# Column sums taken from raw x with per-pair coefficients, a second norm from sums of squares, and modulation in halves and quarters

## The chip, the cores and the metric

One Trainium2 chip, the same program on all eight cores, each with an eighth of the tokens as its own. The metric is the device time in microseconds of the slowest core. Engines are named as in the profile: PE (matmuls), PEld (its weight loads), DVE (vector), ACT (scalar), POOL (GpSimd) and SP, whose queue issues every DMA here.

## The reference

`x` is 2 x 2048 x 1024 in float32. There is no core that can skip the other cores' tokens in the first part, since the "attention" mixes the two batch entries, per feature, over scores summed over all 2048 tokens:

```
mod = (silu(c) @ wmod).reshape(2, 6, 1, 1024)        # sa, ca, ga, sb, cb, gb
ga, gb = sign(.) * maximum(abs(.), 0.25)
h = layernorm(x) * (1 + ca) + sa
q = transpose(h, (2, 0, 1))                          # feature, batch 2, token 2048
prob = softmax(einsum('lnc,lmc->lnm', q, q) / sqrt(2048))
x = x + ga * (h + msg)                               # msg = einsum('lnm,lmc->lnc', prob, q)
h = layernorm(x) * (1 + cb) + sb
x = x + gb * ((silu(h @ Wgate.T) * (h @ Wup.T)) @ Wdown.T)      # 1024 -> 2752 -> 1024
```

The 2 x 2 scores of a feature need five sums over the tokens of the normalised x: of each batch entry, of each one's square, and of the product of the two.

## The kernel before

**Sums.** Each core reads all tokens in 16 pairs (128 tokens of both batch entries, 1 MB, tiles `xt`, a ring of 8). For pair i, DVE takes `bn_stats` and `bn_aggr` (`statistics`, L473, L476), ACT the root (`root`, L346), DVE the reciprocal and the shift (`scales`, L486, L489), and both engines normalise in place: DVE entry 0 (L494), ACT entry 1 (`normalise`, L353). ACT, and POOL for five of the pairs, squares the results (`sq`), POOL multiplies the two entries (`cross`, L307). PE then sums over tokens with weights of 32 columns that hold a one in the first or second (`to_row0`, `to_row1`; `sums`, L741 and L749). Pairs 4 and 5 are the core's own: PE turns them features first, once raw (`x_f`) and once normalised (`xhat_f`).

**Modulation.** `wmod` comes in 12 parts of 2 MB, in groups of 4, 2, 4 and 2 parts: sa and ca, ga, sb and cb, gb. PE does a part in 8 x 4-pass matmuls (`modulate`, L762); ACT or DVE keeps the rows (`keep_rows`), PE turns them (`turn_rows`, L773), DVE takes them (`take`). Parts 0 to 3 come in while the sums run. The last group, gb, is done by DVE during the feed-forward part.

**Mixing.** From the sums DVE works out scores, `prob` and three coefficients for all 8 feature tiles (k) at once, the gate among them (L524 to L587). Then `x_f` is mixed: DVE adds the other entry (L596), ACT makes `scaled` (L401), POOL or DVE adds it (L314, L602). PE sums x over the features in three rounds, DVE subtracts the mean (L609), ACT squares the centred tile (`xsq`), PE sums the squares, ACT takes the root, DVE the reciprocal (L622), and PE spreads it over the partitions (`spread`, L781).

**Feed-forward.** float32 weights and activations are split in a high and a low part, so a product is three matmuls of 128 x 512. `w_hi` is cast by ACT (L414), `w_lo` subtracted by DVE (L614), for units of 8 x 128 columns in a ring of 5; a hidden tile t of 22 takes two units (gate, up), 48 matmuls. Tile 0 is begun while `x_raw`, `x_hi` and `x_lo` are still made, k by k (L864 to L876). The other tiles run from L891, and then the down projection from L917.

**Order.** Each engine runs its instructions in the order written, with semaphores counted. SP's queue is one list: x pairs, with parts 0 and 1 after pairs 7 and 12, then parts 2 to 9, then weight units. A load waits in that queue until the slot it overwrites has been read, and everything behind it waits too.

Of the kernel before, what the change touches and what calls it, by code (L numbers as in the profile page):

```python
# [19 lines left out]
P = 128  # L20
# [10 lines left out]
TURN_AHEAD = 2  # L31
XRING = 8
CROSS_RING = 4
POOL_SQUARES = (2, 5, 8, 11, 14)
CENTRED = ((0, 2), (2, 4), (4, 6), (6, 7), (7, 8))
HALF = 512
NHALF = D // HALF
NCOL = HALF // P
QP = 32
NQUARTER = P // QP  # L40
NSTAT = NQUARTER + 1
# [4 lines left out]
FIRST_G = FIRST_PART[3]  # L46
GB_SLOT = 2
AFTER_PAIR = (7, 12)
AFTER_SUM = (5, 9, 13, 15)
MAX_ROWS = max(PART_COUNTS) * NB  # L50
GB_AFTER_UNIT = 17
GB_TILES = (2, 9)
GB_ROWS, GB_KEPT, GB_TURNED, GB_TAKEN = 13, 14, 15, 16
# [3 lines left out]
W_RING = 5  # L57
NJ = NTILE // 2
# [3 lines left out]
POOL_TILES = (0, 1, 2, 4, 5, 6)  # L62
DVE_LO = (0, 2, 4, 6)
# [3 lines left out]
assert PART_COUNTS[3] * NB == NQUARTER  # L67
# [3 lines left out]
def build(nc, x, wmod, wgu, wgn, wdn, cT, eye, sel, out):  # L71
# [20 lines left out]
    sq = [sb(f"sq{n}", [D], F32, (136 + 4 * n) * K) for n in range(2 * NB)]  # L92
    cross = [sb(f"cross{r}", [D], F32, (152 + 4 * r if r < 2 else 72 + 4 * r) * K) for r in range(CROSS_RING)]
    xhat_f = sb("xhat_f", [KD, T], F32, 160 * K)
    stat_rows = sb("stat_rows", [NHALF, HALF], F32, 136 * K)
    mod_rows = [sb(f"mod_rows{g}", [HALF], F32, (142 + 2 * g) * K) for g in range(3)]
    std_f = sb("std_f", [P], F32, 148 * K)
    rstd_f = sb("rstd_f", [P], F32, 149 * K)
    sum_f = sb("sum_f", [P], F32, 150 * K)
    xd = sb("xd", [KD, T], F32, 88 * K)  # L100
    scaled = sb("scaled", [KD, T], F32, 104 * K)
    xsq = sb("xsq", [KD, T], F32, 120 * K)

    gb_sum = sb("gb_sum", [PART_COUNTS[3] * NB, HALF], F32, (88 + 36) * K)

# [16 lines left out]
    mod_rows.append(small("mod_rows3", [HALF]))  # L122
# [3 lines left out]
    sel_t = small("sel_t", [MAX_ROWS + NSTAT])  # L126
    sel_mod, sel_stat = sel_t[:, 0:MAX_ROWS], sel_t[:, MAX_ROWS:MAX_ROWS + NSTAT]
# [4 lines left out]
    mv = [small(f"mv{r}", [NB, 2]) for r in range(2)]  # L132
    std = [small(f"std{r}", [NB]) for r in range(2)]
    rstd = [small(f"rstd{r}", [NB]) for r in range(2)]
    shift = [small(f"shift{r}", [1]) for r in range(2)]
# [6 lines left out]
    gate_sign = small("gate_sign", [2, NB, KD])  # L142
# [3 lines left out]
    coef_pad = small("coef_pad", [3 * NB * KD + QP - 1])  # L146
    coef = coef_pad[:, 0:3 * NB * KD].rearrange("p (c n k) -> p c n k", c=3, n=NB)
# [10 lines left out]
    rows_set, mixed_done, x2_pool, x2_dve, x_summed = sem("rows_set"), sem("mixed_done"), sem("x2_pool"), sem("x2_dve"), sem("x_summed")  # L158
    shift_done, sum_kept, inv_done, spread_done = sem("shift_done"), sem("sum_kept"), sem("inv_done"), sem("spread_done")
    unit_set, pad_set, eps_set, silu_done = sem("unit_set"), sem("pad_set"), sem("eps_set"), sem("silu_done")  # L160
    x_loaded = [sem(f"x_loaded{r}") for r in range(XRING)]
    wm_loaded = [sem(f"wm_loaded{r}") for r in range(len(wm_at))]
    bn_done, mv_done, std_done, rstd_done = sem("bn_done"), sem("mv_done"), sem("std_done"), sem("rstd_done")
# [801 lines left out]
```

## Time and profile before

| | us |
|---|---|
| median of 3 runs | 500.41 |
| lowest, highest | 499.12, 525.46 |
| span of the profiled execution (slowest core, core 7) | 495.2 |
| spans of the eight cores | 491.3 to 495.2 |
| busy in that span: PE, PEld | 448.2, 330.0 |
| busy: DVE, ACT, POOL | 248.0, 179.7, 66.7 |

The span runs from the first to the last instruction of the slowest core; the device time lies 5.2 us above it at the median. The profile is one execution. It has two regimes: up to about 145 us five engines and the DMA take turns, and from there on PE is busy without a gap.

### The profile page before, as it was taken

The page shows a single profiled execution, that of the slowest core. Times are in us where ns is not written, and L with a number is a line of the kernel's source. Part 1 is how long each engine was busy: PE and PEld are TensorE (multiplying, and loading weights), DVE is VectorE, ACT ScalarE, POOL GpSimd, SP SyncE. Part 2 cuts the span into 40 slices and gives each one's busy share as a digit, 9 for nine tenths or more (in the row PEclk, how much of TensorE's full clock was granted, in tenths as well). Part 3 has the DMA queues.
Part 4 walks back from the last instruction along what each step waited for, and adds up shares of the span by engine and source line. Part 5 has one row for each costly group of instructions (what it writes and reads, how often), then busy time and mean ns, then how long its engine had stood idle before and what let it go on. Part 6 is the DMA issues. An engine that isn't in the chain of part 4 may idle for free.

```text
span 495.2 us, 5897 instructions; the slowest of 8 cores (491.3 to 495.2 us)
## 1 busy us (share of the span) xinstructions
PE 448.2 (91%) x2424; PEld 330.0 (67%) x2424; DVE 248.0 (50%) x395; ACT 179.7 (36%) x228; POOL 66.7 (13%) x45
## 2 busy tenths in 40 slices
PE   0389588978689999999999999999999999999997
PEld 0134122443468888888888878888888777788775
DVE  2899999497973456614356643343425332322100
ACT  2598777364572322214333222232424121221100
POOL 1357677142320000000000000000000000000000
PEclk9999987997899999999999999999999999999999
DMA  7999999999522222273322224323006334234000
GB/s 219 342 334 338 338 334 345 332 336 337 196 82 90 85 87 85 85 255 120 135 85 86 85 85 145 143 92 130 35 1 234 102 115 135 73 129 138 21 23 21
DMA packets 14140, 78.59 MB, mean 159 GB/s; under 512 B 1824, under 2 KB 1952, under 8 KB 10528
## 3 DMA queue, kind: packets, MB, share of 16 engines
q1 hardware_dynamic: 14112, 78.21, 46.7%
q8 instruction: 19, 0.31, 0.2%
q14 instruction: 9, 0.07, 0.0%
HBM read 76.10 MB, written 2.10 MB: 158 GB/s over the span
## 4 chain that ended last, share of the span: by engine, by line
PE 75%; DVE 8%; ACT 1%; issue 1%; DVEq 0%; ACTq 0%
PE ps L891 15%; PE ps L893 15%; PE ps L892 15%; PE ps L920 8%; PE ps L917 8%; PE ps L919 8%; DVE x_f L596 2%; PE ps L741 1%; PE ps L762 1%; DVE x_raw L638 1%; DVE xd L624 1%; PE ps L773 1%; DVE xd L609 1%; DVE w_lo L614 1%; DVE bn L473 1%
## 5 line engine op out<-in xcount | busy, mean ns | idle before, releaser
L891 PE MATMUL ps<-x_hi,w_hi 128*128 128x512 f32 x328 | 127.9, 390 | 0.8 <-DVE w_lo L614 0.8
L893 PE MATMUL ps<-x_hi,w_lo 128*128 128x512 f32 x328 | 127.6, 389 | 0.0
L892 PE MATMUL ps<-x_lo,w_hi 128*128 128x512 f32 x328 | 127.6, 389 | 0.0
L614 DVE TENSOR_TENSOR w_lo<-w_raw,w_hi 128x1024 fp32r<-128x1024 f32 x42 | 51.4, 1230 | 68.6 <-ACT w_hi L414 68.0
L891 PEld LDWEIGHTS ps<-x_hi,w_hi 128*128 128x128 f32 x328 | 61.6, 188 | 14.7 <-DVE w_lo L614 1.2
L892 PEld LDWEIGHTS ps<-x_lo,w_hi 128*128 128x128 f32 x328 | 61.6, 188 | 12.8
L893 PEld LDWEIGHTS ps<-x_hi,w_lo 128*128 128x128 f32 x328 | 61.6, 188 | 12.7
L920 PE MATMUL ps<-h_hi,d_lo 128*128 128x512 f32 (+1 forms) x176 | 69.3, 394 | 0.0
L917 PE MATMUL ps<-h_hi,d_hi 128*128 128x512 f32 x176 | 69.2, 393 | 0.0
L414 ACT CAST w_hi<-w_raw 128x1024 fp32r<-128x1024 f32 x43 | 45.1, 1054 | 64.0 <-DMA w_raw<-wgu 63.6
L741 PE MATMUL ps<-xt,unit 128*32 128x512 f32 x128 | 37.7, 723 | 32.4 <-ACT sq L361 32.0
L919 PE MATMUL ps<-h_lo,d_hi 128*128 128x512 f32 x168 | 65.4, 389 | 0.0
L649 DVE TENSOR_TENSOR d_lo<-d_raw,d_hi 128x1408 fp32r<-128x1408 f32 x16 | 26.0, 1626 | 61.8 <-ACT d_hi L436 61.7
L441 ACT ACTIVATE h_raw<-ps 128x512 f32<-128x512 f32 (+1 forms) x22 | 13.2, 600 | 92.9 <-PE ps L893 92.9
L436 ACT CAST d_hi<-d_raw 128x1408 fp32r<-128x1408 f32 x16 | 22.0, 1377 | 67.7 <-DMA d_raw<-wdn 67.7
L473 DVE BATCH_NORM_STATS2 bn<-xt 128x6 f32<-128x512 f32 x64 | 39.6, 682 | 11.8 <-DMA xt<-x 10.5
L741 PEld LDWEIGHTS ps<-xt,unit 128*32 128x32 f32 x128 | 8.1, 123 | 54.2 <-issue 54.2
L676 DVE TENSOR_TENSOR h_raw<-ps,h_raw 128x512 f32<-128x512 f32 (+1 forms) x22 | 15.2, 692 | 57.4 <-ACT h_raw L441 57.4
L307 POOL TENSOR_TENSOR cross<-xt 128x1024 f32<-128x1024 f32 x16 | 38.9, 2433 | 33.2 <-ACT xt L353 24.8
L920 PEld LDWEIGHTS ps<-h_hi,d_lo 128*128 128x128 f32 (+1 forms) x176 | 33.0, 187 | 9.4 <-issue 2.8
L917 PEld LDWEIGHTS ps<-h_hi,d_hi 128*128 128x128 f32 x176 | 33.0, 188 | 8.3 <-issue 1.7
L741 PE MATMUL ps<-sq,unit 128*32 128x512 f32 x128 | 37.7, 725 | 0.0
(124 smaller groups left out, 414.5 us busy)
## 6 DMA issues: line engine op xcount, KB each, us to landing
wm<-wmod SPq DMA_DIRECT2D x12, 2048.0 KB, 18.7
w_raw<-wgu SPq DMA_DIRECT2D x42, 512.0 KB, 4.2
xt<-x SPq DMA_DIRECT2D x16, 1024.0 KB, 15.1
d_raw<-wdn SPq DMA_DIRECT2D x16, 704.0 KB, 4.8
out<-x_f SPq DMA_DIRECT2D x8, 256.0 KB, 4.3
w_raw<-wgn SPq DMA_DIRECT2D x1, 512.0 KB, 4.4
eye_t<-eye SPq DMA_DIRECT2D x1, 64.0 KB, 8.1
ct<-cT SPq DMA_DIRECT2D x1, 8.0 KB, 8.4
```

The costliest lines, as they stand in the source:

```text
L307: g.tensor_tensor(cross[i % CROSS_RING][:], xt[i % XRING][:, 0, :], xt[i % XRING][:, 1, :], ALU.mult).then_inc(cross_done, 1)
L414: s.copy(w_hi[m % W_RING][:], w_raw[m % W_RING][:]).then_inc(whi_done, 1)
L473: v.bn_stats(bn[i % 2][:, n, h, :], xt[i % XRING][:, n, h * HALF:(h + 1) * HALF]).then_inc(bn_done, 1)
L614: v.tensor_tensor(w_lo[m % W_RING][:], w_raw[m % W_RING][:], w_hi[m % W_RING][:].bitcast(F32), ALU.subtract).then_inc(w_done, 1)
L649: v.tensor_tensor(d_lo[u % D_RING][:], d_raw[u % D_RING][:], d_hi[u % D_RING][:].bitcast(F32), ALU.subtract).then_inc(d_done, 1)
L741: ins = mm(ps[q * QP:(q + 1) * QP, SUMS[h], :], to_row0, of[:, h * HALF:(h + 1) * HALF], start=i == 0, stop=i == NPAIR - 1 and (q + h) % 2 ...
L891: mm(bank, hi[:, w], x_hi[:, k, :], start=k == 0, stop=False)
L892: mm(bank, hi[:, w], x_lo[:, k, :], start=False, stop=False)
L893: ins = mm(bank, lo[:, w], x_hi[:, k, :], start=False, stop=k == KD - 1)
L917: mm(bank, hi[:, w], h_hi[:, t, :], start=t == 0, stop=False)
L919: mm(bank, hi[:, w], h_lo[:, t, :], start=False, stop=False)
L920: ins = mm(bank, lo[0:n, w], h_hi[0:n, t, :], start=False, stop=t == NTILE - 1)
```

## The change

1. **Sums in moments of raw x.** x isn't normalised any more for the sums. DVE computes for each pair the mean and the inverse deviations, and writes them as columns of the PE's weights: `pick[:, i, q, :]` with 4 columns for each of five streams (x0, x1, x0 squared, x1 squared, x0 times x1). The sums of the normalised values follow from the weighted sums of the raw ones and constants summed over the tokens (`constant`, spread by one matmul with `ones`). L494 and 14 of the 16 L353 are gone; in their place are small DVE instructions for a pair, one of 2 elements per partition (`with_eps`), a reciprocal of 4 and five of 1 (two more for own pairs).
2. **Squares and products from raw x.** ACT squares both entries in one instruction of 2048 elements; POOL takes the second entry of pairs 4, 5, 7, 8, 9, 10; the ring of squares has 4 slots. Both wait for x only. Only the two own pairs are normalised, three pairs later, by ACT.
3. **Mixing in halves.** `attention(h)` computes scores, probabilities and coefficients for 4 of the 8 k, then mixes them into `att`; then the other 4. `residual(h)` adds gate times `att` to `x_f`. All on DVE and ACT; POOL has no part in it. The gate comes last.
4. **Second norm from sums of squares.** ACT squares `x_f` itself, PE sums x and squares side by side, and the variance is the mean square less the square of the mean. Two rows are spread (inverse deviation, shift); DVE applies both (`norm`).
5. **Modulation.** Groups of 2, 2, 1, 1, 1, 1, 1, 1, 2 parts: halves of (sa, ca), halves of ga, four quarters of (sb, cb), and gb. Columns of `wmod` are reordered on the host. The last three quarters are multiplied and turned between the first feed-forward matmuls. Part 0 is loaded after pair 11, parts 1 and 2 after the pairs, 3 to 5 after all pairs are summed, 7 to 9 after the mixing has read `xhat_f`, whose place parts 7 and 9 take.
6. **First tiles.** Four units (two tiles) instead of two are begun k by k (`EARLY`); POOL does `w_lo` of units 1 and 2, DVE all of `x_lo`. A sixth weight slot (`SPARE`) is used once.

The core of the diff:

```diff
-POOL_SQUARES = (2, 5, 8, 11, 14)
+POOL_SQUARES = (4, 5, 7, 8, 9, 10)
+BATCHES = tuple((i, i + 1) for i in range(NPAIR))
-PART_COUNTS = (4, 2, 4, 2)
+PART_COUNTS = (2, 2, 1, 1, 1, 1, 1, 1, 2)
+SLOT_OF_PART = (0, 1, 2, 3, 0, 1, 2, 4, 2, 4, 2, 2)
+EARLY = 4
...
+            def with_eps(b):
+                v.tensor_scalar(spreads[:, i:end, 1, :], mv[:, i:end, :, 1], EPS, None, ALU.add).then_inc(eps_added, 1)
+            def coefs(b):
+                dve.wait_ge(std_done, b + 1)
+                dve.wait_ge(eps_added, b + 1)
+                v.reciprocal(pick[:, first:end, 0:4, 0], spreads[:, first:end].rearrange("p i s n -> p i (s n)")).then_inc(inverted, 1)
+                for i in range(first, end):
+                    v.tensor_scalar(pick[:, i, 4, 3:4], pick[:, i, 0, 0:1], pick[:, i, 1, 0:1], None, ALU.mult).then_inc(product_done, 1)
+                    for n in range(NB):
+                        ins = v.tensor_scalar(pick[:, i, n, 1:2], mv[:, i, n, 0:1], pick[:, i, 2 + n, 0:1], -2.0, ALU.mult, ALU.mult)
...
-                        ins = mm(ps[q * QP:(q + 1) * QP, SUMS[h], :], to_row0, of[:, h * HALF:(h + 1) * HALF],
+                        ins = mm(ps[q * QP:q * QP + NCOEF, SUMS[h], :], pick[:, i, q, :], of[:, h * HALF:(h + 1) * HALF],
...
+            attention(0)
+            attention(1)
+            for h in range(NHALF):
+                take_halves(G_GA + h, 2, h)
+                gate_of(0, half_of(h))
+                residual(h)
...
+            v.scalar_tensor_tensor(var_f[:], ps[:, SQUARE_SUM, 0:P], 1.0 / D, square_f[:], ALU.mult, ALU.subtract).then_inc(var_raw, 1)
+            v.tensor_scalar(var_f[:], var_f[:], 0.0, EPS, ALU.max, ALU.add).then_inc(var_done, 1)
...
             for k in range(KD + 1):
                 if k < KD:
                     pe.wait_ge(xhi_done, k + 1)
-                    for m in units_of(0):
+                    for m in range(EARLY):
                         mm(ps[:, m, :], w_hi[m][:, k * P:(k + 1) * P], x_hi[:, k, :], start=k == 0, stop=False)
+                q = k // KQ + 1
+                if q < NQ:
+                    if k % KQ == 0:
+                        modulate(FIRST_PART[G_B + q])
+                    else:
+                        turn_rows(G_B + q)
```

## Rows read from the trace of the kernel before

**Rows 1.** The page's 40 slices of 12.4 us: granted clock, DMA rate.

```profile
PEclk9999987997899999999999999999999999999999
...
GB/s 219 342 334 338 338 334 345 332 336 337 196 82 90 85 87 85 85 255 120 135 85 86 85 85 145 143 92 130 35 1 234 102 115 135 73 129 138 21 23 21
```

**Rows 2.** The chain that ended last: start us, us, what.

```profile
85.34 3.43 PE ps L741 x32
...
89.63 1.72 PE ps L762 x16
...
145.34 0.50 PE ps L891
...
491.30 0.44 PE ps L920
```

**Rows 3.** Timeline of DVE, the first pairs: start us, us, instructions.

```profile
14.11 2.47 DVE L473 BATCH_NORM_STATS2 bn<-xt 128x6 f32<-128x512 f32 x4 [3.58 <-DMA xt<-x]
...
17.86 2.47 DVE L473 BATCH_NORM_STATS2 bn<-xt 128x6 f32<-128x512 f32 x4
20.25 0.33 DVE L476 BATCH_NORM_AGGREGATE mv<-bn 128x2 f32<-128x12 f32 x2
...
21.69 2.48 DVE L473 BATCH_NORM_STATS2 bn<-xt 128x6 f32<-128x512 f32 x4
```

**Rows 4.** Timeline of POOL, three of its instructions.

```profile
80.17 1.90 POOL L302 TENSOR_TENSOR sq<-xt 128x1024 f32<-128x1024 f32 x1 [0.82 <-DVE xt L494]
82.02 2.38 POOL L307 TENSOR_TENSOR cross<-xt 128x1024 f32<-128x1024 f32 x1
...
126.50 2.34 POOL L318 TENSOR_TENSOR w_lo<-w_raw,w_hi 128x1024 fp32r<-128x1024 f32 x1 [11.87 <-ACT w_hi L414]
```

**Rows 5.** Timeline of DVE beside them.

```profile
80.20 1.88 DVE L489 SCALAR_TENSOR_TENSOR shift<-mv,rstd 128x1 f32<-128x1 f32 x1
82.00 2.95 DVE L494 TENSOR_SCALAR xt<-xt,mv,rstd 128x1024 f32<-128x1024 f32 x1
...
127.02 1.84 DVE L631 TENSOR_SCALAR cb<-mod 128x16 f32<-128x16 f32 x1
```

**Rows 6.** All instructions of two lines: durations in ns, min/median/max.

```profile
L489 DVE SCALAR_TENSOR_TENSOR shift<-mv,rstd x16: 159/180/2254, 16.9 to 80.2; 128x1 f32<-128x1 f32 x16
...
L596 DVE SCALAR_TENSOR_TENSOR x_f<-xhat_f,coef_pad,x_f x16: 472/478/1505, 101.8 to 113.4; 128x256 f32<-128x256 f32 x16
```

**Rows 7.** Timeline of DVE between the sums and the feed-forward part.

```profile
94.23 0.26 DVE L524 COPY mod<-ps 128x16 f32<-128x16 f32 x2 [0.76 <-PE ps L773]
...
98.42 0.69 DVE L574 COPY mod_rows<-ps 128x512 f32<-128x512 f32 x1
...
100.33 0.17 DVE L524 COPY mod<-ps 128x16 f32<-128x16 f32 x1 [0.39 <-PE ps L773]
...
101.38 0.35 DVE L587 TENSOR_TENSOR coef_pad<-coef_pad,gate 128x16 f32<-128x16 f32 x3
...
122.81 0.95 DVE L622 RECIPROCAL rstd_f<-std_f 128x128 f32<-128x128 f32 x1 [2.36 <-ACT std_f L417]
```

**Rows 8.** Timeline of ACT in the same stretch.

```profile
101.76 8.02 ACT L401 ACTIVATE scaled<-xhat_f,coef_pad 128x256 f32<-128x256 f32 x16 [2.65 <-DVE coef_pad L587]
...
122.41 0.37 ACT L417 ACTIVATE std_f<-ps,eps_t 128x128 f32<-128x128 f32 x1 [1.01 <-PE ps L787]
```

**Rows 9.** Timeline of PE in the same stretch.

```profile
93.09 1.04 PE L773 MATMUL ps<-sel_t,mod_rows 128*128 128x8 f32 x8
...
110.68 2.07 PE L781 MATMUL ps<-sum_f,rows_of 128*128 128x128 f32 x8 [0.37 <-ACT sum_f L405]
...
124.74 1.16 PE L781 MATMUL ps<-rstd_f,rows_of 128*128 128x128 f32 x8
...
130.30 0.98 PE L864 MATMUL ps<-x_hi,w_hi 128*128 128x512 f32 x2 [3.61 <-ACT x_hi L430]
```

**Rows 10.** Groups by line up to 90 us, one of them: busy us, mean ns, idle.

```profile
L489 DVE SCALAR_TENSOR_TENSOR shift<-mv,rstd 128x1 f32<-128x1 f32 x16 | 11.4, 712 | 0.6
```

More of the change, by code:

```diff
@@ L131, in build @@
     bn = [small(f"bn{r}", [NB, NHALF, 6]) for r in range(2)]
[L132 to L135, printed above, removed]
+    mv = small("mv", [NPAIR, NB, 2])
+    spreads = small("spreads", [NPAIR, 2, NB])
+    shift_own = small("shift_own", [OWN, NB])
+    constant = small("constant", [NSTAT, NPAIR])
+    constants = small("constants", [NSTAT])
+    constants_all = small("constants_all", [NSTAT])
     rows_of = small("rows_of", [NQUARTER, P])
@@ L212, in load_part @@
             def load_part(j):
-                before = [i for i in range(j) if slot_of(i) == slot_of(j)]
+                before = [i for i in range(j) if SLOT_OF_PART[i] == SLOT_OF_PART[j]]
                 if before:
@@ new lines, in root @@
+            def root(b):
+                i, end = BATCHES[b]
+                act.wait_ge(mv_done, end)
+                s.activation(spreads[:, i:end, 0, :], mv[:, i:end, :, 1], ACT.Sqrt, bias=eps_t[:], scale=1.0).then_inc(std_done, 1)
+            def normalise(i):
+                act.wait_ge(coefs_done, BATCH_OF[i] + 1)
+                act.wait_ge(own_shift, i - FIRST_OWN + 1)
+                act.wait_ge(pair_summed, i + 1)
+                act.wait_ge(cross_done, i + 1)
+                act.wait_ge(own_turned, (i - FIRST_OWN + 1) * PIECES)
@@ L416, in _ @@
[L416 to L423 removed]
+            keep_rows(0)
+            chances(0)
+            act.wait_ge(own_kept, OWN_PIECES)
+            for k in range(KH):
+                scaled(k)
+                if k == KH - 2:
+                    keep_rows(1)
+            chances(1)
@@ new lines, in _, with square_of @@
+            s.activation(eps_root[:], eps_t[:], ACT.Sqrt)
+            keep_rows(2)
+            for k in range(KH, KD):
+                scaled(k)
+            def w_hi_cast(m):
+                act.wait_ge(w_loaded[w_slot(m)], 16 * w_loads(m))
+                s.copy(w_hi[w_slot(m)][:], w_raw[w_slot(m)][:]).then_inc(whi_done, 1)
+            def square_of(k):
+                act.wait_ge(x2_done, k + 1)
+                s.activation(xsq[:, k, :], x_f[:, k, :], ACT.Square).then_inc(xsq_done, 1)
@@ new lines, in _ @@
+            for k in range(KH):
+                if k == 2:
+                    keep_rows(3)
+                square_of(k)
+            w_hi_cast(0)
+            w_hi_cast(1)
+            for k in range(KH, KD):
+                square_of(k)
+            act.wait_ge(x_summed, 1)
+            s.activation(square_f[:], ps[:, X_SUM, 0:P], ACT.Square, scale=1.0 / D).then_inc(mean_squared, 1)
+            w_hi_cast(2)
+            act.wait_ge(var_done, 1)
+            s.activation(std_f[:], var_f[:], ACT.Sqrt).then_inc(std2_done, 1)
@@ new lines, in residual @@
+            def residual(h):
+                for k in range(h * KH, (h + 1) * KH):
+                    for n in range(NB):
+                        ins = v.scalar_tensor_tensor(x_f[:, k, batch(n)], att[:, k, batch(n)], gate[:, 0, n, k:k + 1],
+                                                     x_f[:, k, batch(n)], ALU.mult, ALU.add)
+                    ins.then_inc(x2_done, 1)
+            dve.wait_ge(own_kept, OWN_PIECES)
+            attention(0)
+            attention(1)
+            dve.wait_ge(att_done, KD)
```

710 lines of the change are left out of this document (367 added, 343 removed).

## The prediction

> **What bounds the kernel now.** I read the page's slices first, then the chain that ended last, then the timelines of single engines. The slices show a DMA rate of about 336 GB/s in all slices from the second to the tenth and far less after that [rows 1]. The chain shows three milestones [rows 2]. The last product sums of the pairs end at 89.63 us, where the row of L762 begins: I call this point T. At 145.34 tile 1 of the feed-forward part starts, and the last matmul ends at 491.74. Between these last two PE never waits for long. It runs 41 units of 24 matmuls and the 520 of the down projection, 1504 in all, in 346.4 us: 0.230 us each, 11.0 us a tile. The change doesn't touch that stretch. So the time is T, plus the 55.7 us from T to 145.34, plus 346.4, and only the first two terms can move.
>
> What sets T is DVE. An undisturbed pair takes it 21.69 - 17.86 = 3.83 us [rows 3], and 15 pairs from 14.11, where pair 1 has landed, would end at 71.6. They end 10 us later because DVE is held up by POOL: L489 has one element per partition and takes 0.16 us at best and 2.25 at worst [rows 6]. The row of 80.20 shows what holds it: it lasts until 82.08, when POOL's square ends (82.07), and the following L494, usually 0.8 us, lasts until 84.95, just after POOL's product (84.40) [rows 4, 5]. The 16 L489 lose 11.4 - 16 x 0.16 = 8.8 us so [rows 10].
>
> **The change: the pairs.** Gone from DVE are the shift and the 0.8 us of L494. What stays is 2.39 us up to the aggregate and 0.33 for it [rows 3]. The new small instructions are one of 2 elements, a reciprocal of 4 and five of 1. Back to back I give each 0.08, half of the 0.16 of L489 at its best [rows 6], as neighbours overlap, and 0.1 for each of the two or three waits on a result: 0.8 in all. That is 3.5 us a pair, 0.3 less than now. From 14.11, 15 pairs at 3.5 end at 66.6; the last coefficients (0.7), the last pair's sums (3.43 / 2 = 1.7) and products (89.63 - 88.77 = 0.86) [rows 2] give T = 69.9. The DMA allows about the same. At 336 GB/s a pair takes 3.1 us and a part 6.2, so pair 15, with part 0 ahead of pair 12, lands at 14.1 + 14 x 3.1 + 6.2 = 63.7, and statistics, coefficients and sums after it give 70.4. Without stalls T is 70.5.
>
> But the stalls stay. POOL then has 16 x 2.38 + 6 x 1.90 = 49.5 us of work [rows 4] and waits for x and its ring alone, so it is busy for some 70% of the stretch. L631, a tensor_scalar with 16 elements, is held to 128.86 by POOL's 126.50 + 2.34 [rows 4, 5]. with_eps is the same kind of instruction with 2 elements, once a pair. I walked the pairs with these durations, POOL released two pairs at a time when PE has summed the products: with_eps meets a POOL instruction in eight of the last thirteen pairs, for 0.8 to 1.5 us, together 9 us, which makes a pair 4.1. That is close to the 8.8 us of L489, which also comes once a pair. The lower bound is nothing (70.5); the upper one is that the five small instructions are held as well (below). I take 9 us, 0.5 for part 0, which PE multiplies ahead of the last two pairs, and 1 for stretches at the lower clock of 1.2 GHz, as the slices below 9 show [rows 1]: T = 81. **The stage gives 8.6 us.**
>
> At one place a rule of the Trainium skill can be set beside these rows. SBUF — State Buffer, section "Who interferes with whom", says that a DVE instruction contends with GpSimd if it runs in a two-port mode or reads two SBUF tensors, that whichever comes first holds the ports for its whole instruction, and that other DVE instructions don't contend. By that rule L489 (two SBUF inputs), L494 and L631 stall, as the rows show. with_eps, with its even count, stalls too, and the single-element instructions with one tensor input don't: T = 81 by the rule, where the rows alone leave it open from 70.5 to 93.
>
> **From T to the first feed-forward matmul.** Now this takes 130.30 - 89.63 = 40.7 us [rows 2, 9]. After the change, in us after T:
> - DVE takes the first rows at 94.23 - 89.63 = 4.6 now [rows 2, 7]; one matmul for the constants makes it 4.9. From there the coefficients take 100.33 - 94.23, less 0.39 of waiting and 0.6 for the copy L574, 5.1 [rows 7]. Half the width saves nothing on instructions of 16 elements. 10.0.
> - Mixing four k: ACT has 8 of the 16 instructions of L401, 4.0 us [rows 8], a row copy of 0.6 among them, and DVE's last two add 0.8 (472 ns each, starts 0.08 closer [rows 6]). 15.4.
> - The second half does all of it again, 5.2 and 4.9, as DVE can't begin its scores before it has mixed the first half. 25.5.
> - Gate and take, 101.38 - 100.33 = 1.05 [rows 7], residual 8 x 0.4 = 3.2, another 0.7 for rows that ACT copies only after its second square, 1.2 and 3.2 for the second half. 35.0.
> - The last square and sums (0.6, 0.5) lie beside w_lo(0) of 1.2 on DVE. 36.3. Then 0.4 for the variance, and the tensor_scalar on it meets POOL, which has just begun w_lo(1) (2.34 [rows 4]): 2.2 more. 38.9. The root 0.4 [rows 8], the reciprocal 0.95 [rows 7]. 40.2.
> - Two rows are spread where one is spread now at this place. PE has been nearly idle, so I take them at the lower clock, 2.07 for one as at 110.68 (1.16 as at 124.74 otherwise [rows 9]): 3.8. 44.0.
> - Part 6, modulated after the spreads: 1.7 to 3.4 by clock (1.72 in [rows 2]), say 2.6; copy 0.6, turn 1.0 [rows 9], take 0.7, and x_raw with x_hi as now 130.30 - 128.86 = 1.4 [rows 5, 9]. 50.4.
>
> So this stretch is 9.7 us longer. Nothing in the DMA adds to it: part 3 waits for the sums of pair 15 and lands some 8 us after T (6.2 for its bytes, and 2 that I give it for starting up), parts 4 and 5 at 14 and 20, four weight units to 26, part 6 at 32, each before it is used.
>
> **The first tiles.** Now PE takes 145.34 - 130.30 = 15.0 us for 48 matmuls, and 11.0 for the next 48: 26.0. After: 96 x 0.230 = 22.1, three parts and three turns between them (1.7 + 0.9 each, now ahead of the first matmul) 7.8, and 0.5 for the wait for the first h: 30.4, 4.4 more. DVE needs about 2.3 us a k here, PE 3.8, so PE sets the pace; part 8 can be issued when part 6 is multiplied, at 46.6 after T, and so lands at 55, part 9 at 61, and they are wanted at 57 and 65. With them late by 2 us each, 4 would be added. The gain of hiding the normalisation under two tiles is real (4.0 us of PE waiting now), but the quarters cost more.
>
> **Sum.** -8.6 + 9.7 + 4.4 = +5.5 us against the profiled execution, whose span of 495.2 lies 5.2 under the median. 500.41 + 5.5 = 506, 1.1% slower, which is within the 2% that a measurement of this kernel can tell from no change. T would have to be 75.5 to break even.
>
> **Rivals.**
> - *with_eps isn't held.* T = 70.5, with the sum -19.1 + 14.1 = -5: 495.5. With full clock at the spreads and part 6, 2.5 less: 493. For it: two elements are far fewer than 16. Against it: L489 is held with one. 0.22.
> - *The single-element instructions are held too.* POOL's next instruction is often ready, so each could lose another one; but POOL runs out of released pairs while DVE is held, so I put a pair at 4.9 us in place of 4.1: T = 93, 518. It decides from 4.4 us a pair on (T = 85.5), where 2% is passed. For it: L489 has one element too. Against it: L489 reads two tensors, and no row has a one-element instruction with one tensor beside POOL. 0.13.
> - *PE at the lower clock through the pairs.* Two pairs then take 2 x 3.4 + 1.9 = 8.8 us against DVE's 8.2: T = 88, 513. PE would be busy 55% of the time, as now, when a few slices fell. 0.12.
> - *Late quarters.* Up to +4: 510, part of the forecast's range.
> - *Faster by over 2%*: T at 70 and the rest some 5 us shorter than summed, below 490.4. 0.07.
>
> **How the numbers follow.** The forecast has 0.46 and its own range is 501 to 511. The whole range takes in the first rival down to 493 and the third up to 514; left out are the second rival and the last, 0.20. The second and third rival and a little of the forecast (0.03) are slower by over 2%, above 510.4: 0.28. Faster 0.07, the same 0.65.
>
> **What would show it.** In the profile after: with_eps with a mean near 0.7 us and maxima near a POOL instruction, the other small ones near 0.1; the last product sums at 81; the first feed-forward matmul some 50 us later; PE without long gaps for 30 us from there; then again 0.230 us a matmul. If T is near 70, the stall was wrong; if the first matmul comes less than 45 us after T, the mixing in halves overlaps better than I have it. More than 1 us of PE waiting for wm in the first tiles would be the late quarters.

## The result: 2.5% slower, and the profile after

| | before | after |
|---|---|---|
| median, us (4 runs each, side by side) | 500.46 | 512.27 |
| ratio, 95% interval | | 1.025 [1.021, 1.030] |
| span of the profiled execution (core 7 in both) | 495.2 | 510.8 |
| spans of the eight cores, mean | 493.0 | 505.1 |

In some executions one die runs at a lower granted clock and takes longer (one of before and two of after here, three of the four of e5 below); ratios and intervals leave them out, medians don't.

The forecast was 506.0, 1.1% slower, which can't be told from no change. The time is inside its range of 493 to 514, but 2.5% is measurably slower, and the largest chance was on the wrong case.

The page's slices (now 12.8 us each) answer to [rows 1]. The DMA rate, level before, has holes from the fourth slice on, and the granted clock falls to 5 to 8 tenths in slices 8 to 11, where before the lowest slices are at 7. One more slice, the 31st, is at 8.

```profile
PEclk9989999857699999999999999999998999999999
...
GB/s 226 336 343 254 173 324 255 317 323 258 164 248 2 164 207 90 135 105 82 222 108 86 127 119 82 185 93 82 83 0 187 117 135 74 116 135 116 39 21 21
```

The chain that ended last, core 7, answers to [rows 2]. Columns: start us, us, engine, tile, line.

```profile
79.59 1.29 PE ps L859 x12
80.88 3.43 PE ps L835 x32
84.31 0.86 PE ps L843 x8
85.17 0.32 PE ps L908 x2
...
122.21 1.97 DVE var_f L721
...
125.55 2.77 PE ps L880 x16
128.32 2.81 PE ps L859 x16
...
134.74 2.05 PE ps L942 x4
136.79 3.57 PE ps L859 x16
```

T, the end of the last product sums, is 85.17 here. The first feed-forward matmul (L942) starts at 134.74, and tile 2 (first row of L973) at 169.37. The four terms of the prediction, for core 7 and as the mean of the eight cores ("first tiles" is 96 feed-forward matmuls, "rest" all after them, to the end of the span):

| us | before, core 7 | forecast | after, core 7 | before, mean | after, mean |
|---|---|---|---|---|---|
| T | 89.6 | 81 | 85.2 | 87.3 | 80.0 |
| T to first FFN matmul | 40.7 | 50.4 | 49.6 | 40.9 | 50.4 |
| first tiles | 26.0 | 30.4 | 34.6 | 26.0 | 34.0 |
| rest, to the end | 338.9 | 338.9 | 341.4 | 338.8 | 340.8 |

On core 7 the span grew by 15.6 us where 5.5 were forecast. Three terms hold the difference: the first tiles are 4.2 us more than forecast, T is 4.2 more (on the mean of the cores it is 1 less), and the rest is 2.5 more; the term between T and the first tiles is 0.8 less. The rest ran at a granted clock of 0.99, where before has 1.00 (window, busy us and count of PE, PEld, DVE, ACT, POOL, granted clock, DMA share, GB/s):

```profile
169.37:510.80 341.43, 337.94 (x1472) 275.65 (x1472) 126.94 (x149) 85.02 (x97) 0.00 (x0) 0.99 0.31 109
```

In e2, e3, e4 and e9 below the rest takes 339.0 to 339.2, so this loss doesn't come with the change in every execution. What lowers the clock there is open: the changed kernel itself wasn't run again beside the experiments.

**DVE beside POOL.** DVE's timeline in the pairs and at the second norm, and then POOL's. They answer to [rows 3 to 5]. L543 is with_eps, L553 to L559 the one-element instructions.

```profile
52.23 0.72 DVE L543 TENSOR_SCALAR spreads<-mv 128x2 f32<-128x2 f32 x1
...
53.07 0.21 DVE L553 TENSOR_SCALAR pick<-pick 128x1 f32<-128x1 f32 x1
53.20 0.33 DVE L555 TENSOR_SCALAR pick<-mv,pick 128x1 f32<-128x1 f32 x2
53.44 0.33 DVE L559 TENSOR_SCALAR pick<-mv,pick 128x1 f32<-128x1 f32 x2
...
68.01 0.17 DVE L543 TENSOR_SCALAR spreads<-mv 128x2 f32<-128x2 f32 x1
...
71.66 2.18 DVE L543 TENSOR_SCALAR spreads<-mv 128x2 f32<-128x2 f32 x1
...
122.21 1.96 DVE L721 TENSOR_SCALAR var_f<-var_f 128x128 f32<-128x128 f32 x1
```

```profile
51.03 1.90 POOL L363 TENSOR_TENSOR sq<-xt 128x1024 f32<-128x1024 f32 x1
52.88 2.37 POOL L358 TENSOR_TENSOR cross<-xt 128x1024 f32<-128x1024 f32 x1
...
71.46 2.35 POOL L358 TENSOR_TENSOR cross<-xt 128x1024 f32<-128x1024 f32 x1 [0.73 <-DMA xt<-x]
121.74 4.66 POOL L368 TENSOR_TENSOR w_lo<-w_raw,w_hi 128x1024 fp32r<-128x1024 f32 x2 [47.93 <-DVE w_lo L699]
```

with_eps at 52.23 ends at 52.95, when POOL's square ends (52.93). At 71.66 it ends at 73.84, when the product ends (73.81). At 68.01 POOL is idle and it takes 0.17. The one-element rows at 53.07 to 53.77 lie wholly inside POOL's 52.88 to 55.25 and last what they always do. The group of all 16 in the pairs (columns as in [rows 10]):

```profile
L543 DVE TENSOR_SCALAR spreads<-mv 128x2 f32<-128x2 f32 x16 | 12.4, 778 | 0.6
```

So core 7 loses 12.4 - 16 x 0.17 = 9.7 us to these stalls, where 9 were forecast. Eight of its 16 rows are held, four of them for 0.5 us and four for 1.5 to 2.1; the prediction walked eight at 0.8 to 1.5, so the count and the sum fit and the single sizes don't. The group's busy time goes from 6.4 us on core 0 to 12.4 on core 7 and is 9.5 on the mean, so the stall is 6.8 on the mean. How with_eps falls against POOL differs from core to core, and the spread of the spans is wider: the slowest lies 5.7 us above the mean here, before it was 2.2 (over all four executions 4.3; before 1.8 to 2.9, by chip). The metric is the slowest.

### The profile page after: what moved, and what is told of

Read it like the earlier page. It is cut to its first block, busy times and chain, and to the rows that moved or that the text cites. A ratio compares the mean times of both kernels' runs of the same rounds, so it can differ in the third digit from the quotient of the medians.

```text
span 510.8 us, 5764 instructions; the slowest of 8 cores (500.7 to 510.8 us)
## 1 busy us (share of the span) xinstructions
PE 456.6 (89%) x2338; PEld 331.9 (65%) x2338; DVE 249.7 (49%) x539; ACT 167.4 (33%) x216; POOL 55.9 (11%) x38
## 4 chain that ended last, share of the span: by engine, by line
PE 78%; DVE 13%; ACT 3%; issue 3%; DMA 2%; SPq 0%; DVEq 0%; ACTq 0%
PE ps L973 14%; PE ps L975 14%; PE ps L974 14%; PE ps L1002 8%; PE ps L999 8%; PE ps L1001 8%; DVE bn L534 7%; PE ps L859 3%; DMA xt<-x 2%; PE ps L942 2%; ACT att L439 2%; PE ps L957 1%; PE ps L872 1%; PE ps L958 1%; PE ps L835 1%
## 5 line engine op out<-in xcount | busy, mean ns | idle before, releaser
L973 PE MATMUL ps<-x_hi,w_hi 128*128 128x512 f32 x312 | 122.3, 392 | 0.5 <-DVE h_raw L772 0.5
L974 PE MATMUL ps<-x_lo,w_hi 128*128 128x512 f32 x312 | 122.0, 391 | 0.0
L975 PE MATMUL ps<-x_hi,w_lo 128*128 128x512 f32 x312 | 121.9, 391 | 0.0
L699 DVE TENSOR_TENSOR w_lo<-w_raw,w_hi 128x1024 fp32r<-128x1024 f32 x41 | 50.1, 1225 | 70.3 <-ACT w_hi L459 69.6
L973 PEld LDWEIGHTS ps<-x_hi,w_hi 128*128 128x128 f32 x312 | 58.9, 189 | 13.9 <-DVE h_raw L772 0.9
L975 PEld LDWEIGHTS ps<-x_hi,w_lo 128*128 128x128 f32 x312 | 59.0, 189 | 12.2
L974 PEld LDWEIGHTS ps<-x_lo,w_hi 128*128 128x128 f32 x312 | 59.0, 189 | 12.2
L835 PE MATMUL ps<-xt,pick 128*4 128x512 f32 x128 | 34.7, 674 | 33.6 <-DVE pick L559 33.5
L835 PEld LDWEIGHTS ps<-xt,pick 128*4 128x4 f32 x128 | 5.0, 89 | 57.3 <-issue 33.5
L1001 PEld LDWEIGHTS ps<-h_lo,d_hi 128*128 128x128 f32 x168 | 31.9, 190 | 6.4
```

The lines of the kernel that those rows point to most:

```text
L699: v.tensor_tensor(w_lo[w_slot(m)][:], w_raw[w_slot(m)][:], w_hi[w_slot(m)][:].bitcast(F32), ALU.subtract).then_inc(w_done, 1)
L835: ins = mm(ps[q * QP:q * QP + NCOEF, SUMS[h], :], pick[:, i, q, :], of[:, h * HALF:(h + 1) * HALF], start=i == 0, stop=i == NPAIR - 1 and ...
L973: mm(bank, hi[:, w], x_hi[:, k, :], start=k == 0, stop=False)
L974: mm(bank, hi[:, w], x_lo[:, k, :], start=False, stop=False)
L975: ins = mm(bank, lo[:, w], x_hi[:, k, :], start=False, stop=k == KD - 1)
L1001: mm(bank, hi[:, w], h_lo[:, t, :], start=False, stop=False)
```

## The experiments

The stages of every kernel, means of its eight cores. T to FFN is the stretch from T to the first feed-forward matmul. The last columns are the median and the median of the kernel before on the same chip (499.5, 499.9, 497.0 or 497.1, so compare within a row). Even so some 2 us between two chips are no kernel's doing: the mean span of before is 493.0 us in its profiled execution, 495.6 on the chip of e1 to e4, 494.9 on that of e5 to e8 and 493.5 and 493.4 on the last two. Where a gain is a few us, the stages are the surer measure.

| kernel | T | T to FFN | first tiles | mean span | time | before | ratio, interval |
|---|---|---|---|---|---|---|---|
| before | 87.3 | 40.9 | 26.0 | 493.0 | | 500.5 | |
| after | 80.0 | 50.4 | 34.0 | 505.1 | 512.3 | 500.5 | 1.025 [1.021, 1.030] |
| e1 sums alone | 91.0 | 46.0 | 26.0 | 502.0 | 508.5 | 499.5 | 1.018 [1.015, 1.022] |
| e2 with_eps single | 75.8 | 50.1 | 34.0 | 499.0 | 504.0 | 499.5 | 1.010 [1.007, 1.013] |
| e3 part 6 in the gap | 81.2 | 48.5 | 34.1 | 502.8 | 508.4 | 499.5 | 1.016 [1.012, 1.021] |
| e4 unread matmuls | 79.7 | 48.7 | 34.1 | 501.7 | 508.0 | 499.5 | 1.016 [1.013, 1.020] |
| e5 no quarters | 80.5 | 50.0 | 25.9 | 498.1 | 503.8 | 499.9 | 1.008, no interval |
| e6 part 0 early | 79.7 | 50.1 | 33.9 | 505.4 | 511.8 | 499.9 | 1.025 [1.023, 1.026] |
| e7 before, L489 changed | 86.0 | 42.2 | 26.0 | 494.6 | 500.1 | 499.9 | 1.001 [0.999, 1.002] |
| e8 sums alone, mended | 82.0 | 46.8 | 26.0 | 495.3 | 501.2 | 499.9 | 1.003 [1.002, 1.005] |
| e9 both gaps filled | 79.6 | 48.6 | 32.0 | 499.2 | 506.8 | 497.0 | 1.022 [1.016, 1.028] |
| e10 POOL's w_lo later | 80.3 | 47.2 | 33.6 | 500.5 | 505.2 | 497.0 | 1.016 [1.015, 1.018] |
| e11 all of these | 74.3 | 47.3 | 32.2 | 493.1 | 497.7 | 497.0 | 1.001 [1.000, 1.002] |
| e12 part 7 early too | 74.1 | 47.2 | 31.6 | 491.9 | 496.9 | 497.1 | 1.000 [0.999, 1.001] |

On the chip of e5 to e8 the rest took 341 to 345 us on cores 4 to 7, whatever the kernel, in place of 339, so their spans aren't compared with the others'.

### e1: the sums alone

The kernel before with the moment sums of the change, everything from T on as before. The core of the edit, against before:

```diff
-                        ins = mm(ps[q * QP:(q + 1) * QP, SUMS[h], :], to_row0, of[:, h * HALF:(h + 1) * HALF],
+                        ins = mm(ps[q * QP:q * QP + NCOEF, SUMS[h], :], pick[:, i, q, :], of[:, h * HALF:(h + 1) * HALF],
```

> The kernel before with one part of the change: the sums in moments of raw x (weights per pair, squares and products from raw x, with_eps, constants), all else as before, with a ring of 2 for the squares. Theory 1 (the time is T, the end of the last product sums, plus what follows, and only what follows got worse): T falls from a mean of 87.2 over the cores to 80, as it did with the whole change, and the rest stays: 493. Rival (the DMA, which in the kernel before runs at 336 GB/s up to about 120 us, has its last part of wmod no earlier, so an earlier T is waited away in front of it): T about 80 too, but PE waits for wm where it didn't, and the first feed-forward matmul comes at 127 to 130 as before: 498 to 500.

Measured 508.5, 1.8% slower than before: outside both, which had 493 and 498 to 500. T is later, 91.0, and its cause is in PE's timeline (core 1):

```profile
62.40 1.04 PE L782 MATMUL ps<-cross,pick 128*4 128x512 f32 x8
70.28 3.64 PE L795 MATMUL ps<-wm,silu_pad 128*32 128x512 f32 x16 [6.84 <-DMA wm<-wmod]
```

PE waits 6.84 us for part 1, whose place before is behind pair 12 in SP's queue. Pair 12 overwrites pair 4, an own pair, and the new sums turn the normalised pair 4 only behind the sums of pair 7, three pairs later than before. So its load, part 1 and all behind them are late, and the slice of the DMA rate there falls to 121 GB/s. The changed kernel has the same late pair 12 (issued at 54.4 on core 7, the 173 in its slices), but part 0 stands ahead of it.

### e8: the sums alone, with the queue mended

```diff
-AFTER_PAIR = (7, 12)
-AFTER_SUM = (5, 9, 13, 15)
+AFTER_PAIR = (7, 11)
+AFTER_SUM = (5, 11, 13, 15)
```

The diff is against e1; with_eps is as in e2 besides.

> The kernel before with only the moment sums of the change (as in e1_sums_only), with_eps as two one-element instructions, and part 1 loaded after pair 11 and multiplied after the sums of pair 11. In e1_sums_only T was 91.0 us on the mean of the cores against 87.3 before, because PE waited up to 6.8 us for part 1, whose load stood in SP's queue behind pair 12, which waits for the turns of pair 4; and from T to the first feed-forward matmul it took 46.0 us against 40.9, with PE waiting for parts. Theory: with the queue mended and no stall T is about 76, but the transfers, ten parts of 2 MB and 16 pairs ahead of the feed-forward part, keep the DMA at its 336 GB/s until about 120 us as before, so the first feed-forward matmul comes at 124 to 128 and the time is 496 to 500. Rival: the 11 us of T come through to the end: 489.

501.2, about 1 us above the theory's range, and T was 82.0 and not 76. DVE waits for pair 12, which stands behind part 1 in the queue, for 3.2 to 4.4 us on every core (core 7 shown):

```profile
58.47 2.47 DVE L491 BATCH_NORM_STATS2 bn<-xt 128x6 f32<-128x512 f32 x4 [4.08 <-DMA xt<-x]
```

The gain in T, 5.3 us, is gone at the first feed-forward matmul: 128.8 against 128.2 before. T to there takes 46.8 in place of 40.9. The parts explain it: ten have to come in ahead of this point, and the rate before is level at 330 to 345 GB/s up to 124 us [rows 1]. Part 5, the last that the gate and so the mixing needs, lands at 94.2 us on the mean, before at 94.6 (core 7's row in e8):

```profile
93.37 3.61 PE L797 MATMUL ps<-wm,silu_pad 128*32 128x512 f32 x16 [3.27 <-DMA wm<-wmod]
```

In the changed kernel an earlier T does count (e2). That the deferred quarters, which take three parts out of this stretch, are what makes the difference is argued from this and not tested by itself.

### e2: with_eps as two one-element instructions

```diff
-                v.tensor_scalar(spreads[:, i:end, 1, :], mv[:, i:end, :, 1], EPS, None, ALU.add).then_inc(eps_added, 1)
+                for n in range(NB):
+                    ins = v.tensor_scalar(spreads[:, i, 1, n:n + 1], mv[:, i, n, 1:2], EPS, None, ALU.add)
+                ins.then_inc(eps_added, 1)
```

> The changed kernel, with_eps as two instructions of one element per partition in place of one of two elements. Nothing else. Theory (the instruction of two elements is held by POOL's instruction, those of one element are not): L543's total falls from 15.1 us to under 4, its maximum from 2.3 us to about 0.2, the pairs end 6 to 9 us earlier, T near 73 to 76 on core 7, total 505 to 508. Rival 1 (any small instruction on SBUF is held): both halves are held, no gain or a loss of up to 9: 512 to 521. Rival 2 (the x loads behind the own pair set the pace): stalls vanish but DVE waits for x instead, T falls by 3 or less: 509 to 512.

504.0, below the theory's 505 to 508 and by its ratio 8 us less than after. All 32 instructions of core 0 (durations in ns, min/median/max):

```profile
L544 DVE TENSOR_SCALAR spreads<-mv x32: 142/150/155, 9.3 to 69.3; 128x1 f32<-128x1 f32 x32
```

None is held, on any core, with POOL as busy as before the edit (51.2 us up to T on core 0 in both), and T falls by 4.1 on the mean and 9.1 on core 7 (85.2 to 76.1). Their sum is 4.8 us a core; the 15.1 that the expectation gives for the old form is in no core of after, where 12.4 is the most. The 8 us of the ratio are more than the edit's: 4.1 are T, 1.8 are the rest, where after had the lower clock, and some are the spread between cores, which shrinks (494.2 to 501.3, where after has 500.7 to 510.8). The prediction drew on a rule of the Trainium skill here, "SBUF — State Buffer", section "Who interferes with whom": a DVE instruction with one SBUF input contends with GpSimd only in the two-port modes. The traces agree as far as they show it: the form with two elements is held and the single-element form is not. Which mode an instruction ran in, no row says.

### e7: the kernel before, with its own stalled instruction changed

```diff
-v.scalar_tensor_tensor(shift[i % 2][:], mv[i % 2][:, 1, 0:1], -1.0, rstd[i % 2][:, 1:2], ALU.mult, ALU.mult)
+v.tensor_scalar(shift[i % 2][:], mv[i % 2][:, 1, 0:1], rstd[i % 2][:, 1:2], -1.0, ALU.mult, ALU.mult)
```

> The kernel before with L489, which reads two tensors from SBUF with one element each, written as a tensor_scalar with one tensor input and two scalars. Theory by the Trainium skill's rule in SBUF - State Buffer, Who interferes with whom (one element, one tensor input: no contention): L489 itself falls from 0.7 us on the mean to about 0.17, but L494 right behind it is a tensor_scalar over 1024 elements and meets the same POOL instruction, so it takes over most of the stall: T moves by 0 to 3 us, the time is 497 to 500. Rival 1: the stall is L489's own, and T comes 8 us earlier: 492. Rival 2: one-element instructions are held whatever they read: L489 keeps a mean of 0.7 us and nothing changes.

Nothing changes in the time (500.1 against 499.9). Durations of the two lines, core 3 (ns, min/median/max):

```profile
L489 DVE TENSOR_SCALAR shift<-mv,rstd x16: 214/214/215, 15.2 to 77.1; 128x1 f32<-128x1 f32 x16
L494 DVE TENSOR_SCALAR xt<-xt,mv,rstd x16: 803/806/2568, 15.4 to 77.2; 128x1024 f32<-128x1024 f32 x16
```

L489, 2254 ns at worst in [rows 6], is flat at 214. It has one element in both forms and reads the same two values; before both came as tensors, here one comes as the instruction's scalar. So one element is held if two tensors are read and not if one is. T falls by only 1.3: on the mean of the cores L489 falls from 10.6 us in total to 3.4, but the 1024-element L494 behind it, which still meets POOL, rises from 17.4 to 21.1. T to the first feed-forward matmul grows by as much as T falls, as in e8.

### e5: without the quarters

```diff
-            for q in range(1, NQ):
-                load_part(FIRST_PART[G_B + q])
...
-                    if k % KQ == 0:
-                        modulate(FIRST_PART[G_B + q])
-                    else:
-                        turn_rows(G_B + q)
```

> The kernel after without parts 7, 8 and 9: their loads, their products in the first feed-forward loop and their turns are left out, and the columns of part 6 stand for all four quarters (so three quarters of the second modulation are left out of the computation). If the first tiles are long because of PE's work on the quarters, the stretch from the first feed-forward matmul to tile 2 falls from 34.0 us (mean of the cores) by three parts of 1.9 to 3.6 us and three turns of 0.8, to about 25, and the time by 8.5 to 10, to 503 to 504. If the quarters only fill time in which PE would wait for x_hi in any case, as it does in the kernel before (26.0 us for two tiles with nothing between), the stretch stays at 29 or more and the time falls by 5 or less.

The first tiles fall from 34.0 to 25.9, so by the means three parts and three turns cost 8.1 us. The prediction had 7.8 for them. But the means mix different clocks. Core 5 of after and core 1 of e5 are both at 1.2 GHz for 5.7 us of the stretch; they take 34.7 and 25.6, so at equal clock the quarters cost 9.1. And what remains, 25.9, should by the prediction be 22.1 + 0.5. Granted clock in 5 us windows, core 2 (window, busy us and count of PE, PEld, DVE, ACT, POOL, granted clock, DMA share, GB/s), and PE's first row:

```profile
130.00:135.00 5.00, 4.96 (x12) 3.70 (x13) 4.86 (x11) 1.22 (x2) 0.00 (x0) 0.50 0.01 3
135.00:140.00 5.00, 5.00 (x22) 3.90 (x21) 4.34 (x9) 2.34 (x4) 0.00 (x0) 0.96 0.00 0
```

```profile
130.04 3.82 PE L938 MATMUL ps<-x_hi,w_hi 128*128 128x512 f32 x8 [1.90 <-ACT x_hi L487]
```

PE enters the feed-forward part at 0.50 of full clock, 1.2 GHz, and does 12 matmuls in the 5 us in which it later does 22. On this core that is most of the 3 us, and none of it was in the sum. On cores 0 and 7 the stretch at the lower clock is shorter (3.4 us) and PE waits 0.7 us for x_hi as well, and the first tiles take 25.6 all the same.

### e4 and e9: unread matmuls in PE's gaps

e4 has 16 ahead of the spreads; e9 has those and 6 more behind the turn of part 6:

```diff
+            idle_fill(16)
             spread(RSTD, rstd_f, inv_done)
             spread(SHIFT, shift_f, shifts_done)
             modulate(FIRST_PART[G_B])
             turn_rows(G_B)
+            idle_fill(6)          # e9 alone
```

> The changed kernel with 16 more matmuls (silu columns by x_f, into bank 0, which nobody reads then) between the sums of squares and the spreads, where PE is idle for 3.9 us; their results aren't used. Theory (clock): at full clock they fit in the gap, the spreads and part 6 run at full clock, 1.1 us and up to 1.9 less, and the loop 1 to 3 less: 507 to 510. Rival (waits, not clock): nothing gained, or up to 3 us lost if the extra work overruns the gap: 512 to 515.

> The kernel after with matmuls whose results nobody reads put into PE's idle time: 16 ahead of the spreads as in e4_warm, and 6 more between the turn of part 6 and the first feed-forward matmul, where PE sits idle for 1.9 us. Theory: the first tiles are 34.0 us long instead of 30.4 because on most cores PE enters them at 1.2 GHz and runs its first 4 matmuls and part 7 there (2.0 and 3.6 us instead of 0.9 and 1.9); cores without that took 32.0. In e4_warm the stretch stayed at 34.1, as PE was idle again behind the turn. With both gaps filled it comes to 32.1 to 32.5 on the mean, and the time falls by 4 to 6 against after, to 506 to 508. Rival: the 34.0 us are the waits for x_hi and x_lo and the size of the quarters, whatever the clock: then they stay at 34, and the time is that of e4_warm, 508.

e4 shortened T to the first feed-forward matmul by 1.6 us (spreads, part 6 and turn at full clock). It left the first tiles at 34.1, where its theory had 1 to 3 us less, as PE was idle for 1.9 us again behind the turn. Its time of 508.0 lies in the theory's range all the same: beside after's mean span it gains 1.6 us in the rest, which the edit doesn't touch. e9 brought the first tiles to 32.0 on each of the eight cores (in after: 32.0 to 34.8). The same stretch on core 7, first after, then e9: the windows around the first feed-forward matmul, and the rows.

```profile
127.00:136.00 9.00, 6.38 (x34) 3.69 (x33) 5.50 (x11) 2.59 (x5) 0.00 (x0) 0.69 0.44 146
136.00:150.00 14.00, 14.00 (x72) 7.27 (x71) 8.34 (x17) 3.95 (x7) 0.00 (x0) 0.84 0.73 263
```

```profile
134.74 2.05 PE L942 MATMUL ps<-x_hi,w_hi 128*128 128x512 f32 x4 [1.90 <-ACT x_hi L491]
136.72 3.64 PE L859 MATMUL ps<-wm,silu_pad 128*32 128x512 f32 x16
```

```profile
124.00:131.00 7.00, 6.15 (x50) 3.64 (x52) 3.98 (x10) 1.27 (x4) 0.99 (x1) 1.00 0.12 37
131.00:136.00 5.00, 4.94 (x32) 2.27 (x28) 4.86 (x9) 2.38 (x4) 0.00 (x0) 1.00 0.98 272
```

```profile
129.74 1.91 PE L934 MATMUL ps<-x_f,silu_pad 128*32 128x512 f32 x12
131.71 1.16 PE L948 MATMUL ps<-x_hi,w_hi 128*128 128x512 f32 x4
132.80 1.93 PE L859 MATMUL ps<-wm,silu_pad 128*32 128x512 f32 x16
```

The four matmuls and part 7 take 136.72 - 134.74 = 1.98 and 3.64 us at the lower clock, 132.80 - 131.71 = 1.09 and 1.93 at the full one: 2.6 us together, the whole difference between 34.6 and 32.0.

The gap of 1.9 us alone doesn't decide it. It is there on all eight cores of after, but core 4 is granted full clock from its first feed-forward matmul on and takes 32.0 without any filling:

```profile
127.82:134.00 6.18, 6.18 (x38) 3.90 (x39) 5.67 (x13) 2.52 (x5) 0.00 (x0) 1.00 0.65 255
```

Cores 0, 2 and 3 spend 3.4 us of the stretch at the lower clock and take 33.6 to 33.7; cores 1, 5, 6 and 7 spend 5.3 to 5.8 us there and take 34.6 to 34.8. So the loss is half of the time at the lower clock, 0 to 2.7 us by core and 2.0 on the mean. With both gaps filled no core falls. Which cores fall when the gap is open stays open, and no run fills the second gap alone.

The time doesn't show it: 506.8 is a ratio of 1.022, against 1.025 for after, with an interval that holds it. The mean span over its four executions is 500.4 (after 505.6), but the slowest core lay 5.0 above it, as with_eps still stalls; in one execution a single core took 509.1 where the next had 501.2.

### e3: part 6 ahead of the spreads

```diff
+            modulate(FIRST_PART[G_B])
             spread(RSTD, rstd_f, inv_done)
             spread(SHIFT, shift_f, shifts_done)
-            modulate(FIRST_PART[G_B])
```

> The changed kernel, with part 6 of the modulation multiplied ahead of the two spreads, where PE is idle for 3.9 us, and not behind them. Theory (the first tiles take 34 us and not 30 because PE enters them at the lower clock after idling, and part 6 stands in the chain for nothing): 2.8 us less from T to the first feed-forward matmul, and the clock up in the first k, 1 to 3 us less in the 34: 507 to 508.5. Rival (the loop is long because of waits for rows, x_hi and parts, not by the clock): 2.8 us less ahead of the loop and the loop unchanged, 509.5; and if part 6 lands too late for the earlier place, nothing is gained, 512.

T to the first feed-forward matmul falls by 1.9, about what part 6 takes; the theory had 2.8. The first tiles stay at 34.1, so the 1 to 3 us that it expected there from the clock didn't come: PE is idle again behind the turn, for 2.9 to 3.6 us. Its time of 508.4 equals e4's: the same gap, used for work in the one and for nothing in the other.

### e10: POOL's w_lo held back

```diff
-            pool.wait_ge(w_done, 1)
+            pool.wait_ge(std2_done, 1)
```

> The kernel after with POOL's first w_lo (1.9 us) held back by one wait until the root of the second norm is taken, so that it can't hold the tensor_scalar on var_f, 1.96 to 2.1 us where it takes 0.2 alone. Theory: the variance is ready 1.8 us earlier, T to the first feed-forward matmul falls from 50.4 to 48.6, and the time by 1.8, to 510. Rival: w_lo of units 1 and 2 is late for the first tiles then, or another DVE instruction (reciprocal, shift) is held in place of that one: no change, 512.

The row on var_f, 2.10 us on core 3 in after, becomes

```profile
117.61 0.23 DVE L721 TENSOR_SCALAR var_f<-var_f 128x128 f32<-128x128 f32 x1
```

and T to the first feed-forward matmul falls by 3.2, not 1.8; 0.7 of it lies ahead of the second norm, where the edit does nothing. PE's gap ahead of the spreads shrinks from 3.88 to 2.00 us on that core, and the spreads take 1.16 and 1.06 in place of 1.67 and 1.92: a stall on DVE can cost PE's clock as well. On six of the eight cores both spreads then take 2.05 us together, in after on one.

### e6: part 0 two pairs earlier

```diff
-AFTER_SUM = 13
+AFTER_SUM = 11
```

> The kernel after with part 0 multiplied after the sums of pair 11 instead of pair 13, one constant. Theory: at the end of the pairs PE is behind DVE; the last product sums end 4.8 us after DVE's last coefficients (mean of the cores) where 2.6 are needed (1.7 for the sums of one pair, 0.9 for the products), since part 0 and the sums of pairs 14 and 15 queue up behind pair 13. With part 0 ahead of pair 12 that queue is gone: T comes 2 us earlier and the time falls by about 2, to 510. Rival: the 1.9 us of part 0 delay the release of a pair's buffers and the squares for as long, and T stays.

No gain that can be measured. From DVE's last coefficient to T it is 3.8 us in place of 4.8, one less as meant, but on these executions the last coefficient came 0.7 later. The 3.8 can't fall to 2.6: the coefficients of pairs 14 and 15 come within 0.9 us of each other, so PE has the sums of both to do.

### e11 and e12: all together, and one quarter out of the loop

e11 has e2, e6 and e10, part 6 ahead of the spreads, and 8 and 6 unread matmuls. e12 also moves part 7:

```diff
             turn_rows(G_B)
-            idle_fill(6)
+            modulate(FIRST_PART[G_B + 1])
+            idle_fill(5)
```

> The kernel after with all of it: with_eps as two one-element instructions, part 0 after the sums of pair 11, part 6 multiplied ahead of the spreads, POOL's w_lo held back, 8 unread matmuls ahead of the spreads and 6 ahead of the first feed-forward matmul. If the causes are separate the gains add up: -4 to -5 for T (e2), -1 for part 0, -1.9 for part 6 (e3), -1.8 for the variance, -1.5 to -2 in the first tiles, together 10 to 12 off 512: 500 to 502, level with the kernel before. If part of them hide each other, as when T comes earlier and parts 3 to 5 are then late, it stays at 503 to 505.

> The kernel of e11_all with part 7, the second quarter, multiplied between the turn of part 6 and the first feed-forward matmul, where PE has 3.6 us without work, in place of 6 unread matmuls (5 more follow). Its load is issued when the mixing is done, some 15 us earlier. If the quarters cost PE's own time because they stand in the loop, one less there takes 1.9 us off the 32.0 of the first tiles: 30.2, and the time is 495 to 496 on a chip where the kernel before takes 497, a ratio of 0.996 to 0.998, faster than both kernels. Rival: part 7 lands too late for that place, the first feed-forward matmul waits for it instead, and the time stays level with the kernel before or is 1 to 2 us above.

e11 is 12 us under after by its ratio, where 10 to 12 were expected, and level with the kernel before. Of the mean span 5.7 us are T, 3.1 the stretch to the first feed-forward matmul, 1.7 the first tiles, and 1.5 the rest, which no edit touches. e12 took part 7 (1.9 us) out of the loop and the loop got only 0.6 shorter: 31.6 where 30.2 was expected, and a ratio of 1.000 where 0.996 to 0.998 was. PE's timeline, core 4:

```profile
123.23 1.15 PE L951 MATMUL ps<-x_hi,w_hi 128*128 128x512 f32 x4
124.97 1.20 PE L951 MATMUL ps<-x_hi,w_hi 128*128 128x512 f32 x4 [0.59 <-ACT x_hi L491]
...
129.55 1.20 PE L951 MATMUL ps<-x_hi,w_hi 128*128 128x512 f32 x4 [0.66 <-ACT x_hi L491]
```

Without the part between them, the first k wait for x_hi. e12 is level with before too: its cores' mean span over 11 executions is 492.2, 1.2 us under that of before, but in the time of the slowest core this doesn't show. No version here beats the kernel before by more than the measurement tells.

## Why the prediction was wrong where it was, point by point

- **T.** The forecast was 81 by 70.5 without stalls, 0.5 for part 0, 1 for the clock and 9 of stall. The stall was right in kind and, on core 7, in size (9.7 by the group, 9.1 by e2). "Without stalls" was too early: e2 has 75.8 where these terms give 72.0. An undisturbed pair takes 3.7 us there (on core 7 DVE's rows of 61.74 and 65.45), not 3.5, which is 3 us over 15 pairs, and the tail behind the last coefficient is 4.7, not 4.1. On the mean the smaller stall hid this (80.0 for 81). On core 7, the one the sum was made for, T was 85.2, so the gain of 8.6 was 4.4.
- **One core's profile.** The 9 us were walked as if certain. They differ by core, 3.7 to 9.7, and the metric takes the worst. Before, the two held instructions made up for each other: L489 and L494 together take 27.7 to 28.6 us on every core. The wider spread is 3.5 us of the loss in the profiled execution (5.7 above the mean in place of 2.2) and some 2 over all of them.
- **T to the first feed-forward matmul.** 50.4 forecast, 49.6 on core 7 and 50.4 on the mean. On core 7 the steps came where they were forecast: the halves mixed at 15.4 and 25.3 us after T (15.4 and 25.5), the residual done at 35.4 (35.0), the reciprocal at 40.3 (40.2). The stall on var_f (2.2 forecast, 1.96 - 0.23 = 1.7) is in its place. The exact 50.4 of the mean is partly luck. "Nothing in the DMA adds to it" holds on core 7, where PE waits 1.9 us for part 3 and DVE's steps don't slip, but on core 1 a wait of 4.5 us for that part makes the first half 4.2 late, and on the mean of the cores such waits add 1 us. The two spreads, on the other hand, take 2.9 us on the mean and not 3.8.
- **The first tiles: the step that failed.** "96 x 0.230 = 22.1 [...] 30.4, 4.4 more". Measured 34.0 on the mean, 34.6 on core 7. What was missing is the clock, 2.6 us on core 7 and 2.0 on the mean: the sum has no term for it. The prediction took the spreads and part of part 6 at the lower clock and then let PE begin the loop at full clock, with 1.9 us of idleness in between. e9 and core 4 of after show it. The other 1.6 is mostly in the quarters, which cost 9.1 us at equal clock (e5) and not 7.8: a round of two k with a part takes 8.59 us (PE's matmuls at 144.10 and 152.69) where 8.1 were taken. The trace of before had the clock in it already. Its "4.0 us of PE waiting now" are 1.6 us of waits and 1.7 us of the lower clock, as PE enters its loop there at 0.54:

```profile
130.30:133.80 3.50, 3.18 (x7) 2.09 (x8) 3.50 (x7) 2.15 (x5) 1.28 (x1) 0.54 0.19 80
```

- **The base.** "The time is T, plus the 55.7 us from T" holds for the changed kernel, where T and the end move together (e2). For the kernel before it doesn't: e7 and e8 move T by 1.3 and 5.3 and the first feed-forward matmul by less than 1, since parts come in at the DMA's rate until 124 us. The sum had only the net of the two and didn't suffer from it.
- **The rivals.** With_eps not held (T 70.5): excluded, as was that the one-element instructions are held. Late quarters: on no core did PE wait for wm from 125 to 170 us. PE at the lower clock had been considered in the pairs, at 513, where the granted clock was 0.96 on core 7; it was not considered in the first tiles, where it cost 2 to 2.6 us. The sum also left out the rest, at a granted clock of 0.99 (2.5 us on core 7).

## What to carry to other kernels

Price a gap of PE with the clock that may follow it: here the gap ahead of the loop cost its own length and, by core, 0 to 2.7 us more in the stage behind, and a stall on another engine that widens such a gap can be charged twice. Where the collisions of two engines differ by core, take the sum for the slowest core, not for a typical one. And before an early stage is shortened, ask whether the next milestone waits for it or for the DMA queue: with one part late in SP's list (e1) T came 3.7 us later than before, and with it mended (e8) T came 5.3 earlier and the next milestone no earlier at all.

## What was not expected of the hardware

A one-element DVE instruction lasts up to 2.25 us beside POOL if it reads two tensors and 0.214 us flat if it reads one tensor and a scalar (L489 in both forms), and two of 0.15 us replaced one of 0.17 to 2.4. And 22 unread matmuls made PE's own work faster: with them the first tiles are 2 us shorter on the mean and the stretch ahead of them 1.8.
